# First attention's sums: the ELU's last step on GpSimd instead of VectorE

**Profiler page.** One profiled execution on the slowest core, in us unless ns is written; L12 is line 12 of the kernel. 1 busy time (PEld: TensorE's weight loads), 2 busy tenths in 40 slices (PEclk: granted clock), 3 DMA queues, 4 the chain that ended last, 5 costly groups with the idle time before them and its releaser, 6 DMA issues. The chain is left out here.

```text
span 5870.1 us, 77746 instructions
## 1 busy us (share of the span) xinstructions
PE 3739.3 (64%) x19719; PEld 2531.2 (43%) x19719; DVE 3908.2 (67%) x14046; ACT 2747.0 (47%) x6856; POOL 4080.4 (70%) x4002
## 2 busy tenths in 40 slices
PE   5997888888158878886877455547775846660000
PEld 3554555555035555554555344435564623330000
DVE  8997999999344444443555466656658958787553
ACT  5996677776311111111555466532234758890000
POOL 7777777777777767776777577757770067774777
PEclk9998999999555555555566556567887968885555
DMA  2112444332123333333454355423325857873221
GB/s 54 50 50 83 138 157 158 137 107 91 58 74 100 102 90 94 100 100 114 141 159 149 105 158 158 148 93 100 100 86 197 309 127 143 148 142 114 95 94 50
DMA packets 414906, 685.61 MB, mean 117 GB/s; under 512 B 283648, under 2 KB 290407, under 8 KB 409221
## 3 DMA queue, kind: packets, MB, share of 16 engines
q1 hardware_dynamic: 281038, 550.53, 26.5%
q0 software_dynamic: 129216, 130.87, 13.0%
q10 hardware_dynamic: 4342, 0.79, 0.1%
HBM read 310.94 MB, written 373.78 MB: 117 GB/s over the span
## 5 line engine op out<-in xcount | busy, mean ns | idle before, releaser
L773 POOL DMA_INDIRECT G<-states,srcq x1568 | 1580.4, 1008 | 491.4 <-issue 476.5
L1453 DVE SCALAR_TENSOR_TENSOR R<-R,same,G 128x64 f32<-128x64 f32 x1568 | 448.7, 286 | 701.4 <-DMA G<-states,srcq 585.9
L2276 ACT COPY AT<-PS 128x512 f32<-128x512 f32 (+1 forms) x494 | 284.7, 582 | 1311.9 <-PE PS L1945 829.3
L1930 PE MATMUL PS<-ident,HH 128*128 128x128 f32 x1964 | 447.3, 374 | 571.6 <-DVE HH L1360 319.7
L1930 PEld LDWEIGHTS PS<-ident,HH 128*128 128x128 f32 x1964 | 321.5, 196 | 691.5 <-DVE HH L1360 351.2
L1945 PEld LDWEIGHTS PS<-WD,AT 128*128 128x128 f32 x2358 | 486.1, 305 | 174.7 <-issue 174.3
L1945 PE MATMUL PS<-WD,AT 128*128 128x64 f32 x2358 | 539.8, 404 | 0.0
L854 POOL DMA_INDIRECT out_nodes<-O,dstq x392 | 395.2, 1008 | 184.6 <-issue 120.8
L773 POOL DMA_INDIRECT EE<-node_info,srcq x392 | 408.4, 1042 | 128.2 <-issue 128.2
L773 POOL DMA_INDIRECT PG<-in_x,srci x392 | 400.0, 1020 | 132.8 <-issue 127.6
L773 POOL DMA_INDIRECT PG<-in_x,dsti x392 | 408.5, 1042 | 120.1 <-issue 118.5
(11 more groups left out here) (474 smaller groups left out, 10051.8 us busy)
## 6 DMA issues: line engine op xcount, KB each, us to landing
states<-O SPq DMA_DIRECT2D x70, 896.0 KB, 3.6
HH<-states SPq DMA_DIRECT2D x56, 896.0 KB
total<-R SPq DMA_DIRECT2D x56, 896.0 KB, 3.6
XB<-resid SPq DMA_DIRECT2D x42, 896.0 KB, 6.6
states<-HH SPq DMA_DIRECT2D x28, 896.0 KB, 3.8
G<-states,srcq POOLq DMA_INDIRECT x1568, 2.5
resid<-XB SPq DMA_DIRECT2D x28, 896.0 KB, 6.9
xl_of_src<-O SPq DMA_DIRECT2D x14, 1792.0 KB, 6.9
```

Source lines behind the costliest of these rows:

```text
L773: return pool.indirect_dma_start(to, None, table_, bass.IndirectOffsetOnAxis(ap=idx, axis=0), bounds_check=bound, oob_is_err=False).then_i ...
L1453: row = dve.scalar_tensor_tensor(out=R[:, b, j * D:(j + 1) * D], in0=row_before, scalar=same[:, bass.ds(i * C + j, 1)], in1=G[:, b, j * D: ...
L1930: last = pe.transpose(PS[:, 4 + k, q * P:(q + 1) * P], HH[:, b, (g * G4 + q) * D2:(g * G4 + q + 1) * D2], ident[:])
L2276: act.copy(AT[:, k, 0:n * P], PS[:, 4 + k, 0:n * P]).then_inc(s_copied, 1)
```

**Timings so far.**

| | before |
|---|---|
| median of 3 runs | 5878.86 us (5868.04 to 5885.05) |
| profiled execution | 5872.08 us, span 5870.1 us |
| VectorE busy | 3908.2 us (67%) |
| GpSimd busy | 4080.4 us (70%) |
| TensorE busy | 3739.3 us (64%) |
| ScalarE busy | 2747.0 us (47%) |

**Computes.**

```python
p = jnp.exp(e - m[dst])
z = jax.ops.segment_sum(p, dst, num_segments=n)
alpha = p / (z[dst] + 1e-16)
out = jax.ops.segment_sum(xl[src] * alpha[:, :, None], dst, num_segments=n)   # 4 heads x 32 = 128 columns
...
h = gatv2(x, edge_index, Wl1, bl1, Wr1, br1, att1, bias1, H1, C1, True)
h = jax.nn.elu(h)
out = gatv2(h, edge_index, Wl2, bl2, Wr2, br2, att2, bias2, H2, C2, False)
```

**Change tried.** The last step of the ELU for the 98 full groups moves from VectorE (one instruction of two operations, in halves of 256 columns) to GpSimd, as a minimum with 1 in place over 512 columns, a wait for it, and an addition over 512 columns. VectorE keeps the rows and the products; the second product of a group now stands after its third row, and the two extra turns of the loop for the lag are gone. At the start of a chunk VectorE also waits for the transposes of the chunk two before. The single row behind the last group stays on VectorE.

```diff
@@ -901,6 +901,12 @@
             after("att1")
             gather(VB[:], states[3], last_tail4, 3 * ROWS - 1, s_patch)
             gathers("att1", states[3], srci, lambda i, it, b: pool.wait_ge(s_left, GROUPS * (i - 1)))
+            after("soft1")
+            for n in range(ALL):
+                pool.wait_ge(s_exp, n + 1)
+                exps = SX[:, n % 2, 0:512]
+                step(pool.tensor_scalar(exps, exps, 1.0, None, ALU.min))
+                pool.tensor_tensor(ELU[n % 4], ELU[n % 4], exps, ALU.add).then_inc(s_elu, 1)
             after("sum1 patch")
             gather(HH[:, 0, 0:D2], by_row(total_g1, D2), at_tail, ROWS - 1, s_patch)
             pool.wait_ge(s_out, before["sum1", "group"] + AHEAD + GROUPS * CHUNKS + 1)
@@ -1658,6 +1664,7 @@
                 b, j = i % 2, g * G4 + q
                 if j == 0 and i >= 2:
                     dve.wait_ge(s_st[b], before["sum1", "st"] + 16 * (i // 2))
+                    dve.wait_ge(s_turned, before["sum1", "group"] + GROUPS * (i - 1))
                 if q % 2 == 0:
                     dve.wait_ge(s_ready, before["sum1", "ready"] + 2 * n + q // 2 + 1)
                 if i + j:
@@ -1666,36 +1673,27 @@
                 dve.scalar_tensor_tensor(out=R[:, b, j * D2:(j + 1) * D2], in0=row_before, scalar=same[:, i * C + j:i * C + j + 1],
                                          in1=XL[b][:, j * D2:(j + 1) * D2], op0=ALU.mult, op1=ALU.add).then_inc(s_scan, 1)
 
-            def elu(n, some):
-
-                dve.wait_ge(s_exp, n + 1)
-                return dve.scalar_tensor_tensor(out=ELU[n % 4][:, some], in0=SX[:, n % 2, some], scalar=1.0, in1=ELU[n % 4][:, some],
-                                                op0=ALU.min, op1=ALU.add)
-
             dve.sem_inc(s_elu, AHEAD)
             for k in range(3):
                 weights(0, k)
             for half in range(2):
                 weigh(0, half)
-            for n in range(ALL + SUM_LAG):
+            for n in range(ALL):
                 i, g = divmod(n, GROUPS)
                 for q in range(G4):
-                    if n < ALL:
-                        sum_row(n, q)
-                    if q < 2 and n + 1 < ALL:
-                        weigh(n + 1, q)
+                    sum_row(n, q)
+                    if q % 2 == 0 and n + 1 < ALL:
+                        weigh(n + 1, q // 2)
                     if q == 1 and 1 <= g <= 3 and i + 1 < CHUNKS:
                         weights(i + 1, g - 1)
-                    if q >= 2 and n >= SUM_LAG:
-                        made = elu(n - SUM_LAG, slice((q - 2) * 256, (q - 1) * 256))
-                        if q == 3:
-                            made.then_inc(s_elu, 1)
             step.reset()
             barrier()
             dve.wait_ge(s_patch, before["sum1", "patch"] + 16)
             dve.wait_ge(s_carry, before["sum1", "carry"] + 1)
             tt(HH[:, 0, 0:D2], HH[:, 0, 0:D2], PS[:, 3, 0:D2], ALU.add).then_inc(s_ready, 1)
-            elu(ALL, slice(0, P)).then_inc(s_elu, 1)
+            dve.wait_ge(s_exp, ALL + 1)
+            dve.scalar_tensor_tensor(out=ELU[ALL % 4][:, 0:P], in0=SX[:, ALL % 2, 0:P], scalar=1.0, in1=ELU[ALL % 4][:, 0:P],
+                                     op0=ALU.min, op1=ALU.add).then_inc(s_elu, 1)
             barrier()
```

**Effect.** New time over old: 1.0167, so slower.

The changed kernel takes 5977.34 us (median of 4 runs, 5973.2 to 5981.01) against 5881.95 us before (4 runs). The ratio is 1.0167 with a 95% interval of 1.0148 to 1.0185: 95 us slower.

What follows compares the result with a forecast made beforehand. VectorE was taken to bound the first attention's sums, at 2.50 us per group; 2.14 us plus GpSimd's 1.8 us gave 3.9, or 3.6 us, over 98 groups likeliest 125 us more: 6004 us, range 5872 to 6060 us.

Steps and rivals of the forecast that it cites:

- the mechanism: In the first attention's sums, VectorE's two-operand SBUF instructions and GpSimd's SBUF-reading ones exclude each other; slower, chance 0.75.
- the sum: Per group of four rows in the first attention's sums: VectorE 2.14 us plus GpSimd 1.8 us, giving 3.9 us.
- VectorE alone: VectorE's time per group without the ELU halves: 2.50 - 0.68 + 0.32 = 2.14 us.
- gaps between rows: Next row follows after 0.42 us, an independent instruction after 0.26 us; if gaps fall into GpSimd's turns, 3.6 us per group.
- GpSimd's length: GpSimd's work per group over 512 columns: minimum 0.5 to 0.9 us, addition 1.0 to 1.5 us, together 1.8 us.
- Exclusion for the whole of both: GpSimd's minimum and addition never compute beside VectorE in this stage: 3.9 or 3.6 us per group, 110 to 140 us more.
- The other side: The engines do not block each other; GpSimd's 1.8 us hide under VectorE's 2.14 us, 35 us saved; faster, chance 0.18.

**Why the prediction held, and where its terms were wrong.**

**Outcome.** Slower was forecast, 6004 us in a range of 5872 to 6060 us; it took 5977 us, 95 us slower. The direction and the mechanism were right. Two sizes in the sum were not, and since one was too small and the other too large, it is in part luck that the forecast of 125 us more came so near.

**Main cause.** GpSimd's addition of two SBUF operands and VectorE's instructions of two SBUF operands exclude each other for most of the addition. With GpSimd's minimum left out and the addition kept, the kernel was 100 us slower than with nothing on GpSimd (5963.8 against 5864.2 us), and VectorE's rows and products were busy for 93 us longer. In the changed kernel a product beside the addition takes 1.50 us in place of 0.42 us. Over the stage VectorE's rows and products add up to 337.4 us against 217.1 us with nothing on GpSimd, 120 us more, and the stage is 335.7 against 213.1 us, 123 us longer: the stretched instructions account for it. With fills of the same length in place of both, which write but do not read, rows took 348 to 357 ns and products 421 to 431 ns, near the 345 and 418 ns with nothing on GpSimd. The prediction said that every VectorE instruction of the stage reads two operands from SBUF. The rows and products do; a reciprocal that reads one, wholly inside an addition, kept its 0.85 us. The Trainium skill, "SBUF — State Buffer", section "Who interferes with whom", states this case, a VectorE instruction with two SBUF inputs against a GpSimd instruction that reads SBUF, and for the addition the trace agrees.

**VectorE alone: right.** The sum gave it 2.14 us per group and 35 us of saving, less than the time of the ELU halves, since they had filled gaps between rows that now stand bare. With GpSimd's arithmetic left out it took 2.17 us per group, and the kernel was 39 us faster than before.

**GpSimd's length: wrong.** The minimum was put at 0.5 to 0.9 us from fills and one small operation; it takes 1.49 us even when VectorE is idle. The addition took 1.26 us undisturbed (1.27 and 1.28 us beside an idle VectorE), within its 1.0 to 1.5 us. Together they take 2.75 us in place of the 1.8 us of the sum; the middles of its own two ranges add up to 1.95 us. A fill's 0.83 ns per column does not price an operation that reads: the minimum takes 1.49 us / 512 = 2.9 ns per column. The Trainium skill, "GPSIMD Engine Reference", section "4.1 Engine selection", calls one-input operations roughly line-rate; this minimum is slower than the two-input addition, and the measurement decides.

**Exclusion for the whole of both: wrong.** The sum added all of GpSimd's time to VectorE's, 3.9 us per group, or all but about 0.3 us that the gaps between rows might take up, 3.6 us. For the addition this was near: it costs VectorE 93 us / 98 = 0.95 us per group, 0.31 us less than its 1.26 us. For the minimum it was not: alone it costs only 17 us in the kernel, 19 us / 98 = 0.2 us per group of its 1.49 us, since it stops VectorE at its start only. The Trainium skill, "SBUF — State Buffer", section "Terms", has the shared ports held for the full instruction; for the minimum the trace differs, and the measurement decides. With the right lengths and the forecast's full exclusion a group would have taken 2.17 + 2.75 = 4.92 us; with the exclusion that was measured it is 2.17 + 0.95 + 0.2 = 3.3 us, near the 3.43 us of the trace. The too short length and the too complete exclusion together gave 3.6 to 3.9 us.

**The other side: not open.** The strongest case against was that GpSimd's 1.8 us hide under VectorE's 2.14 us, for 5844 us. With fills of the same length as the minimum and the addition, and with VectorE's rows and products near their own length, the kernel was still 27 us slower than before: GpSimd's pace of 2.78 us per group is longer than the 2.52 us that a group took with the ELU on VectorE. With these two lengths the move could not win here even without the shared access.

**What stays open.** Why the minimum stops VectorE only at its start was not tried. The parts add up to a little less than the whole: 17 + 100 - 39 = 78 us against 95 us measured on another chip. In the changed kernel each GpSimd instruction also meets VectorE at other places than it does alone (its product took 756 ns on average, with the addition alone 481 ns). In the traces of the stage the parts add up to 213.1 + 94.9 + 20.1 = 328.1 us against 335.7 us, so about 8 of these 17 us lie in the stage itself; the rest may be the difference of the chips, which was not separated.

**What to carry to other kernels.**

Before work goes from VectorE to GpSimd, ask two things of the stage: does GpSimd's own length per round fit under the present period of the round, and do both engines read two operands from SBUF at the same time. Price the length from an operation of the same kind, since a fill's length says little of one that reads. Two engines that are each nearly always busy in the profile may still be taking turns: compare the mean ns of one instruction before and after, not the busy share.

**What the runs showed that was not expected.**

- GpSimd's minimum with a constant over 128 x 512 float32 took 1.49 us, its addition of two tensors of the same size 1.26 us.
- A one-input GpSimd instruction stretched a two-operand VectorE instruction only at its start, by about 0.3 us; beside the two-input one it ended only after the addition had ended (a product took 1.50 us, ending 0.29 us after it).
- GpSimd's fills left rows and products at 348 and 421 ns, but VectorE's small `TENSOR_SCALAR` (128 x 112, in place) went from 217 to 605 ns on average beside them, while its reciprocal of the same size stayed at 845 ns (850 ns before). The Trainium skill, "SBUF — State Buffer", section "Who interferes with whom", says that `tensor_scalar` can enter a mode of two ports and can then contend with GpSimd; the longer times agree. There are 14 of these, about 5 us in all.
- With nothing on GpSimd the DMA share in the stage rose to 0.96 of the window at 355 GB/s, from 0.84 at 308 GB/s, and TensorE was busy for 38.77 of 40 us: in that form three resources are near their ends together.
